# Routing of a two-layer mixture-of-experts tower as one unrolled pipeline, its norms inside the attentions, and a last scatter into the output

**Profiler page.** One profiled execution on the slowest core, in us unless ns is written; L12 is line 12 of the kernel. 1 busy time (PEld: TensorE's weight loads), 2 busy tenths in 40 slices (PEclk: granted clock), 3 DMA queues, 4 the chain that ended last, 5 costly groups with the idle time before them and its releaser, 6 DMA issues. The chain is left out here.

```text
span 2276.0 us, 32655 instructions
## 1 busy us (share of the span) xinstructions
PE 1871.2 (82%) x10332; PEld 1316.5 (58%) x10332; DVE 1352.6 (59%) x3222; ACT 763.1 (34%) x1465; POOL 996.6 (44%) x744
## 2 busy tenths in 40 slices
PE   0488888896558893799999999999984479999995
PEld 0366666674346683455555655556544367777774
DVE  3455555562365764588888889887663444444442
ACT  0034444453212431354444445444430002222221
POOL 7422222210124343577576675755441044444442
PEclk9889999998657997799999999999996559999998
DMA  3122221221212221000000000000004212222222
GB/s 99 28 57 43 43 43 42 44 44 55 71 57 61 75 91 61 25 4 22 15 8 19 5 22 12 11 1 1 1 1 208 92 33 36 37 39 38 38 38 74
DMA packets 68578, 96.25 MB, mean 42 GB/s; under 512 B 12893, under 2 KB 53250, under 8 KB 67267
## 3 DMA queue, kind: packets, MB, share of 16 engines
q1 hardware_dynamic: 46004, 63.35, 9.7%
q0 software_dynamic: 21648, 30.69, 6.5%
q10 hardware_dynamic: 768, 0.20, 0.0%
HBM read 51.19 MB, written 26.87 MB: 34 GB/s over the span
## 5 line engine op out<-in xcount | busy, mean ns | idle before, releaser
L304 DVE CUSTOM_DVE_ANT_0 a_junk<-a_scores,attn0.causal_wide 128x128 f32<-128x128 f32 (+3 forms) x384 | 180.9, 488 | 192.4 <-PE a_scores L576 191.5
L912 POOL TENSOR_TENSOR c_sums<-c_sums,c_probs 128x1024 f32<-128x1024 f32 x96 | 229.5, 2391 | 118.1 <-ACT c_probs L969 115.8
L969 ACT ACTIVATE c_probs<-c_turned 128x1024 f32<-128x1024 f32 x192 | 197.0, 1026 | 226.1 <-PE c_turned L1112 226.1
L746 DVE TENSOR_REDUCE c_nmax<-c_scores 128x2 f32<-128x1024 f32 x192 | 230.4, 1200 | 68.1 <-PE c_scores L1098 66.4
L428 ACT ACTIVATE a_probs<-a_turned 128x512 f32<-128x512 f32 (+3 forms) x384 | 162.6, 441 | 209.1 <-PE a_turned L590 203.3
L1545 POOL DMA_INDIRECT ffn_acc<-ffn_y,ffn_order x71 | 112.6, 1586 | 195.5 <-ACT ffn_y L1643 189.6
L1536 POOL DMA_INDIRECT ffn_x<-ffn_src,ffn_order x142 | 137.7, 970 | 128.6 <-DVE ffn_weight L1598 85.8
L772 DVE RECIPROCAL c_den<-c_den 128x128 f32<-128x128 f32 x192 | 179.4, 939 | 13.1 <-ACT c_den L1007 12.9
L1136 PE MATMUL c_y_ps<-c_probs,c_v 128*64 128x512 f32 x768 | 183.5, 598 | 0.2 <-ACT c_y L1009 0.2
L912 POOL TENSOR_TENSOR c_sums<-c_probs 128x1024 f32<-128x1024 f32 x48 | 113.9, 2373 | 127.2 <-ACT c_probs L969 127.1
L1577 DVE COPY ffn_mxTa<-ffn_mxT_ps 128x128 f32<-128x128 f32 x142 | 41.2, 290 | 215.1 <-PE ffn_mxT_ps L1664 215.1
(11 more groups left out here) (290 smaller groups left out, 4383.0 us busy)
## 6 DMA issues: line engine op xcount, KB each, us to landing
ffn_y<-ffn_y SPq DMA_DIRECT2D x71, 96.0 KB
ffn_src<-ffn_xn_all SPq DMA_DIRECT2D x16, 392.0 KB, 5.5
a_k_stack<-a_hi SPq DMA_DIRECT2D x48, 128.0 KB, 3.1
a_q_stack<-a_hi SPq DMA_DIRECT2D x96, 64.0 KB, 2.8
ffn1.up<-in_L_up SPq DMA_DIRECT2D x1, 4608.0 KB, 27.8
a_k_stack<-a_lo SPq DMA_DIRECT2D x24, 128.0 KB, 3.1
a_q_stack<-a_lo SPq DMA_DIRECT2D x48, 64.0 KB, 2.2
c_z<-ffn_src SPq DMA_DIRECT2D x8, 384.0 KB, 3.2
```

Of the source, the lines that this page charges most:

```text
L304: nc.vector.tensor_tensor_reduce(junk[:, m % 2, 0:(q + 1) * P], rows_ps[:, m % 2, 0:(q + 1) * P], w["causal_wide"][:, (T - 1 - q) * P:T * ...
L746: nc.vector.tensor_reduce(nmax[:, u % 2, t:t + T + 1:T], rows_ps[:, :, :], AX, ALU.max).then_inc(s["max_done"], 1)
L912: nc.gpsimd.tensor_tensor(total, before, probs[:, u % 2, j, :, :], ALU.add).then_inc(s["summed"], 1)
L969: nc.scalar.activation(probs[:, u % 2, j, :, :], cols_ps[:, :, :], ACT.Exp, scale=D1 ** -0.5).then_inc(s["exp_done"], 1)
```

**Old kernel.**

| what | value |
|---|---|
| profiled execution, its time | 2277.82 us |
| its span | 2276.0 us |
| TensorE busy (granted clock 0.908 on the mean) | 1871.2 us, 82% |
| VectorE busy | 1352.6 us, 59% |
| ScalarE busy | 763.1 us, 34% |
| GpSimd busy | 996.6 us, 44% |
| 1000 to 1050 us (second attention) | TensorE busy 48.81 us of 50, VectorE 43.76, GpSimd 31.05, clock 1.00 |
| 1740 to 1800 us (second routing) | TensorE busy 41.01 us of 60, VectorE 13.13, clock 0.59 |
| 1800 to 1820 us (second routing) | TensorE busy 2.08 us of 20, VectorE 16.63, clock 0.50 |

**Computes.**

```python
h = tok(x)
h = h + L0_attn(layernorm(h))          # 12 heads of 16, causal, rope
h = h + L0_ffn(layernorm(h))           # router: gelu(x@w1+b1)@w2+b2 -> softmax -> top 2 of 8
                                       # experts of width 256; then layernorm(x + moe)*gamma + beta
h = h + L1_attn(layernorm(h))          # 12 heads of 64
h = h + L1_ffn(layernorm(h))           # router: x@router.T -> softmax -> top 2 of 8, experts of width 768
```

**Modification.**

`route` and `assign` become one function, `dispatch`. The layernorm ahead of the experts moves into the attentions' pipelines (`leave_...`): moments on VectorE, root and normalisation on GpSimd (the last sequence's on VectorE), in place in `hid`; the residual goes to DRAM before (`keep_rows`: to `ffn_acc` in the first layer, to `out` in the second) and the normalised rows after (`send_rows`). The second attention therefore reads the residual back from DRAM. `dispatch` is one block, unrolled over sequences, without a loop or barriers inside: TensorE turns sequence n, gates sequence n - 1 and scores n - 2; the top 2 are taken from the logits by rounds of eight tiles, and the exponential acts on the sorted values later. The prefix sum over tiles is done by products, and products of counts and of marks are in the rounded type (F32R). Weights are loaded inside that block; two barriers before the experts go. The last scatter adds into `out`, which has 128 spare rows more, and the copy of `ffn_acc` to `out` goes.

```diff
@@ second_attention (the first attention has the same)
+                def leave_stats(q, ts):
+                    wait_taken(dve, ("O", (q, ts.start // 2)))
+                    for t in ts:
+                        nc.vector.bn_stats(stats2[:, t, :], hid[:, q * T + t, :]).then_inc(s["stats2_done"], 1)
...
+                def leave_last(q):
...
+                        nc.vector.tensor_scalar(hid[:, q * T + t, :], hid[:, q * T + t, :], mv2[:, t, 0:1],
+                                                rstd2[:, t:t + 1], ALU.subtract, ALU.mult).then_inc(s["normed2"], 1)
...
+                def leave_norm(q, ts):
+                    pool.wait_ge(s["rstd2_done"], 2 * q + 2)
+                    pool.wait_ge(kept, 16 * (BATCH + q + 1))
+                    for t in ts:
+                        nc.gpsimd.tensor_scalar(hid[:, q * T + t, :], hid[:, q * T + t, :], mv2[:, t, 0:1],
+                                                rstd2[:, t:t + 1], ALU.subtract, ALU.mult).then_inc(s["normed2"], 1)
...
+                def keep_rows(q):
+                    wait_taken(sp, ("O", (q, 0)))
+                    wait_taken(sp, ("O", (q, 1)))
+                    sp.wait_ge(kept, 16 * (BATCH + q))
+                    sp.dma_start(acc[q * SEQ:(q + 1) * SEQ, :].rearrange("(t p) c -> p t c", p=P),
+                                 hid[:, q * T:(q + 1) * T, :]).then_inc(kept, 16)
...
@@ dispatch, in place of route and assign
-        with nc.Fori(0, ALL // R) as r:
...
-                cur, d = 0, 1
-                while d < ALL:
-                    chain(nc.vector.tensor_copy(run[:, 1 - cur, 0:d, :], run[:, cur, 0:d, :]))
-                    chain(nc.vector.tensor_tensor(run[:, 1 - cur, d:ALL, :], run[:, cur, d:ALL, :],
-                                                  run[:, cur, 0:ALL - d, :], ALU.add))
-                    cur, d = 1 - cur, 2 * d
...
+                for r in range(ROUNDS):
+                    choose(r)
...
+                for n in range(BATCH + 4):
+                    if n < BATCH:
+                        turn(n)
...
+                    if first_layer and 0 <= n - 1 < BATCH:
+                        gate(n - 1)
+                    if 0 <= n - 1 - first_layer < BATCH:
+                        score(n - 1 - first_layer)
+                    r, odd = divmod(n - 5, G // T)
+                    if not odd and 0 <= r < ROUNDS:
+                        count(r)
...
+                def count(r):
+                    pe.wait_ge(s["marked"], r + 1)
+                    for t in range(r * G, (r + 1) * G):
+                        nc.tensor.matmul(ps_c[:, t * E:(t + 1) * E], before[:, :], both[:, t, :], start=False, stop=False)
+                        ins = nc.tensor.matmul(ps_c[:, (t + 1) * E:(ALL + 1) * E], ones[:, :],
+                                               both[:, t:t + 1, :].broadcast_to([P, ALL - t, E]), start=False,
+                                               stop=(t == ALL - 1))
...
-                        ins = nc.tensor.matmul(order_ps[:, 0:SLOT_TILES], rank_mark[:, c % 2, i, :],
-                                               tile_mark[:, c % 2, i, :], start=(c == 0 and i == 0),
+                        ins = nc.tensor.matmul(order_ps, rank_mark[:, c % 2, i, :], numbered_mark[:, c % 2, i, :],
+                                               start=(c == 0 and i == 0),
...
@@ experts
-            nc.vector.memset(xTb[0:CB, :, :], 0.0)
-            nc.all_engine_barrier()
-            nc.vector.memset(xTb[0:1, :, :], 1.0)
-            nc.all_engine_barrier()
...
-                    for g in range(BATCH):
-                        part = slice(g * SEQ, (g + 1) * SEQ)
-                        sp.dma_start(out[part, :], acc[part, :]).then_inc(stored, 16)
-                    sp.wait_ge(stored, 16 * BATCH)
```

More of the change, by code:

```diff
@@ L202, in first_attention @@
     turn_of = {use: i // BANKS + 1 for i, use in enumerate(order)}
-    first, last = -66, max(filled_at) + 2
+    first, last = -66, SEQ_STEPS * (BATCH - 1) + 82
+    src, acc, kept, rows_sent = scratch["src"], scratch["acc"], scratch["kept"], scratch["rows_sent"]
     def uses(step, *kinds):
@@ L365, in _ @@
                         moments(q)
-                wait_taken(dve, ("O", (BATCH - 1, 1)))
+                    for half in range(2):
+                        if (q := seq_at(n, 66 + half)) is not None:
+                            leave_stats(q, range(2 * half, 2 * half + 2))
+                    if (q := seq_at(n, 68)) is not None:
+                        leave_moments(q)
+                    if seq_at(n, 74) == BATCH - 1:
+                        leave_last(BATCH - 1)
+                dve.wait_ge(s["normed2"], T * BATCH)
             @block.gpsimd
@@ L418, in _ @@
                             copy_ones(q)
+                    if (q := seq_at(n, 69)) is not None:
+                        leave_root(q)
+                    for t in range(T):
+                        if (q := seq_at(n, 74 + t)) is not None and q < BATCH - 1:
+                            leave_norm(q, range(t, t + 1))
             @block.scalar
@@ L655, in second_attention @@
     turn_of = {use: i // BANKS + 1 for i, use in enumerate(order)}
-    first, last = -48, max(filled_at) + 2
+    first, last = -48, SEQ_STEPS * (BATCH - 1) + 49
+    src, rows_sent, kept = scratch["src"], scratch["rows_sent"], scratch["kept"]
+    earlier, acc = scratch["acc"], out
     def uses(step, *kinds):
@@ L865, in _ @@
                         moments(q)
-                wait_taken(dve, ("O", (BATCH - 1, 1)))
+                    for half in range(2):
+                        if (q := seq_at(n, 33 + half)) is not None:
+                            leave_stats(q, range(2 * half, 2 * half + 2))
+                    if (q := seq_at(n, 35)) is not None:
+                        leave_moments(q)
+                    if seq_at(n, 40) == BATCH - 1:
+                        leave_last(BATCH - 1)
+                dve.wait_ge(s["normed2"], T * BATCH)
             @block.gpsimd
@@ L960, in _ @@
                         add_bias(q)
+                    if (q := seq_at(n, 36)) is not None:
+                        leave_root(q)
+                    for half in range(2):
+                        if (q := seq_at(n, 40 + T * half)) is not None and q < BATCH - 1:
+                            leave_norm(q, range(2 * half, 2 * half + 2))
             @block.scalar
@@ L1276, in sb @@
             return ctx.enter_context(nc.sbuf_tensor(f"{tag}_{name}", shape, dt))
-        s = signals(nc, ctx, tag + "assign", """step shifted exp_done marked counts_in_psum weighed
-            tile_found rank_marked tile_marked numbered""")
-        e = sb("probs", [P, ALL, E])
-        top, norm = sb("top", [P, ALL]), sb("norm", [P, ALL])
+        s = signals(nc, ctx, tag + "dispatch", """step xT_in_psum xTa_done xTb_done ones_in gate_in_psum gate_done
+            logits_in_psum logits_taken marked consts_in count_begun counted shifted exp_done weighed tile_found rank_marked
+            tile_marked numbered""")
+        xTa, xTb = sb("xTa", [P, 2, SEQ]), sb("xTb", [CB, 2, SEQ])
+        gT = sb("gT", [GATE_HID + 1, 2, SEQ])
+        before, ones = sb("before", [P, P], F32R), sb("ones", [P, P], F32R)
+        logits, e = sb("logits", [P, ALL, E]), sb("e", [P, ALL, E])
         best, where, wheref = sb("best", [P, ALL, 8]), sb("where", [P, ALL, 8], U32), sb("wheref", [P, ALL, 8])
         pick = sb("pick", [P, 2, ALL, E])
-        both, tmp = sb("both", [P, ALL, E]), sb("tmp", [P, ALL, E])
-        run = sb("run", [P, 2, ALL, E])
-        full = sb("full", [P, E, ALL])
+        both = sb("both", [P, ALL + 1, E], F32R)
+        run, tmp = sb("run", [P, ALL, E]), sb("tmp", [P, 2, ALL, E])
+        norm, shares, gap = sb("norm", [P, ALL]), sb("shares", [P, ALL, 2]), sb("gap", [P, ALL])
+        extra = sb("extra", [P, ALL, 4])
         tiles, first, last = sb("tiles", [P, E]), sb("first", [P, E]), sb("last", [P, E])
@@ L1307, in chain, with choose @@
                     dve.wait_ge(s["step"], n)
-                chain(nc.vector.tensor_reduce(top[:, :], logits[:, :, :], AX, ALU.max))
-                nc.vector.tensor_tensor(e[:, :, :], logits[:, :, :], top[:, :].unsqueeze(2).broadcast_to(wide),
+                def choose(r):
+                    part = slice(r * G, (r + 1) * G)
+                    some = [P, G, E]
+                    dve.wait_ge(s["logits_in_psum"], G // T * (r + 1))
+                    nc.vector.tensor_copy(logits[:, part, :], ps_l[:, r % 2, 0:G * E].rearrange("p (t e) -> p t e", t=G)
+                                          ).then_inc(s["logits_taken"], 1)
+                    dve.wait_ge(s["logits_taken"], r + 1)
+                    for t in range(r * G, (r + 1) * G):
+                        ins = nc.vector.max(best[:, t, :], logits[:, t, :])
+                    chain(ins)
+                    for t in range(r * G, (r + 1) * G):
+                        ins = nc.vector.max_index(where[:, t, :], best[:, t, :], logits[:, t, :])
```

(94 more changed lines are left out.)

465 lines of the change are left out of this document (204 added, 261 removed).

**Predicted.** No engine was taken to be full around the change, and the routings' new pipelines to be TensorE-bound. Gains and costs of 50 + 34 + 14 + 4 - 4 = 98 us gave 2180 us, between 2140 and 2222.

**Outcome.** The edit saved 5.2% of the run time.

The changed kernel takes 2162.1 us (median of four runs, 2158.52 to 2163.8), the kernel before beside it 2280.31 us: ratio 0.9482, 95% interval 0.946 to 0.9503. That is 118 us less; the spans of the two profiled executions, 2276.0 and 2161.6 us, differ by 114.4.

What follows compares the result with a forecast made beforehand.

Steps and rivals of the forecast that it cites:

- Norms, barriers and the pipeline: Both routings, from last residual through the looped part: about 59 us for 90 and 62 for 81, a gain of 50 us.
- the assumption on the clock: TensorE-bound pipelines of the routings: 45 us in the second, 48 in the first, the clock rising part of the way.
- the fixed part: Left exposed in each routing beside the pipeline: the last sequence's norm, about 9 us, and one boundary, about 5.
- Index arithmetic: In each routing, losing the prefix sum and taking the exponential later saves about 10 us.
- Marks: In each routing, rounded marks become VectorE's and GpSimd's, some 2.6 us a chunk for 3.4: 7 us less.
- Closing copy: At the kernel's end, without the copy: traffic of 10 us and a gap of 4 before it go, 14 in all.
- Barriers before the experts: Ahead of the experts, fewer barriers give 4 us.
- Norms inside the attentions: Added GpSimd normalisations and VectorE moments in both attentions: a cost of 4 us for both, the second having TensorE near full.
- The strong way to a slower kernel: Norm work, about 6.5 us per sequence, stalls attentions in all 16 sequences (104 us): about 2285 us; slower given 0.03.

**Why the prediction was right.**

The kernel was forecast at 2180 us (2140 to 2222) and took 2162.1. The plan held: the serial work between the full stages went, and little was paid for it. One term, the norms, barriers and pipeline, was mis-sized by 16.5 us, and inside it the assumption on the clock failed.

**The main cause of the outcome** is that serial work which no other work covered left the two routings: the pass of norms over all 32 tiles, the barriers of a four-round loop, three quarters of the choice of the experts, and a prefix sum of small VectorE instructions. From the last residual of an attention to the first experts' tile the first routing went from 143.2 to 83.9 us and the second from 151.5 to 104.6, 106 of the 114 us between the traces. Two parts of it were measured by undoing them alone. With the norms back behind the attentions the kernel took 2201.9 us, 40 more; with the rounds of eight tiles no longer overlapping, 2194.8 us, 33 more.

**Norms, barriers and the pipeline: forecast 50 us, measured 66.5.** This is the mis-sized step. The forecast took the pipeline of a routing to be TensorE-bound, 45 us in the second and 48 us in the first, "since the clock should rise part of the way". It is TensorE-bound in both, but the clock did not rise part of the way in either. In the first it was 0.89 over the first 13 us and 1.00 (2.4 GHz) from then on, and the pipeline took 36.5 us. In the second it stayed at 0.50 (1.2 GHz), and it took 53.5, with TensorE busy all the time. Rounds of eight tiles there take 13.3 us with the counts. Before, they took 13.6 without them, with TensorE busy for 31.4 of 40.9 us at a clock of 0.63. What overlap filled, the lower clock took back: without overlap that routing grew by 5 us only, the first by 25. The two errors, 11.5 us to the good and 8.5 to the bad, nearly cancel, and that is luck. What is left is the fixed part: 14 us had been set aside in each routing, 9 for the last sequence's norm and 5 for the boundary. The norm took 4.6 us in both (from the last residual, at 558.59 and 1655.09, to the last normalised row), and with the boundary it came to 5.9 us in the first and 9.4 in the second, 12.7 less. With these the term comes from 50 to 66. The size of the fixed part was read from both traces and not tested by itself.

**That the second clock is made by TensorE's own work** was shown by one more edit. With the second router's scores as two products of 512 columns and four of 8 per sequence, in place of eight of 8, the clock there was 0.83, the stretch to the last logits fell from 62.9 to 51.1 us, and the kernel took 2148.0 us, 14 less. At equal clock the new form is the longer one (5.4 us a sequence against 4.0), so the gain is the clock's. It is not chance either: in three edits that left this pipeline alone the clock there was 0.50 again. In both kernels weights were at first being loaded at about 400 GB/s, and in the changed kernel the clock stayed at 0.50 after that traffic had stopped, so traffic is not what holds it down. The Trainium skill, page "TensorE: Matmul & The Clock Gate", section "What's actually happening", says that the gate follows how busy TensorE has been, and that it opens after sustained activity. By that rule alone the second pipeline would have run at full clock; the trace disagrees, with 53 us of almost unbroken busy time at 0.50, and the measurement decides. Which feature of the work counts was not isolated.

**Index arithmetic: forecast 20 us, measured 24.** From the last logits to the first mark it takes 11.0 us, against 23.3 and 22.8. The forecast named the prefix sum and the later exponential. In the second routing these gave 4.3 of the 11.7 us: 3.6 of prefix sum and 2.4 of arithmetic ahead of the choice went, and 1.7 more is spent waiting for TensorE's counts, under which the exponential now lies. The larger part, 5.6 us, is the choice of the experts, which the forecast did not name. It took 8.3 us for all 32 tiles in one piece; now three of its four rounds lie under the pipeline, and 2.7 us are left. The last 1.8 are shorter arithmetic ahead of the marks. So the size was near, and the reason for half of it was missing.

**Marks: forecast 14 us, measured 12.7 in the traces.** TensorE's pace of 3.41 us a chunk (the marks of eight tiles for one of their two experts) gave way to 2.76; 2.6 had been said, as VectorE's and GpSimd's. The 2.76 is a ring of all three engines over two buffers: 1.29 us of VectorE's mark, 2.06 of GpSimd's product, 1.92 of TensorE's products and 0.24 between them are 5.51 us for two chunks. The forecast's 8 x 0.42 us for TensorE before comes to the right pace by a chance of the numbers: a chunk there was 16 records of 0.42 us, each starting 0.21 us after the one before. With the marks' products unrounded again the pace was 3.41 us and the kernel took 2173.2 us, 11 more.

**Closing copy: forecast 14 us, measured 11.8.** The end now comes 7.0 us after the last scatter is issued, against 18.9. With the copy alone put back the kernel took 2173.8 us.

**Barriers before the experts: forecast 4 us, measured 3.** This is read from the two traces and was not undone alone.

**Norms inside the attentions: forecast a cost of 4 us, measured 3.8** for all that changed between the routings. With the norms taken out again that stretch was 6 us shorter in its trace, so that the rest of the change seems to have won about 2 there; traces of this stretch scatter by almost 8 us, so the split is not settled, and that 3.8 meets the forecast of 4 may be luck. The first attention lost nothing: its last residual comes at 559.3 us before and 559.2 after. The strong way to a slower kernel, all 6.5 us per sequence of added norm work on the attentions' path, would have shown 52 us in the second attention; it is ruled out.

The parts that were undone alone add up to 95 us (40, 33, 11, 12). They are not additive. Rounds apart also contain the choice of the experts, which before came after them, and they change the clock. The index arithmetic was not undone by itself; its 24 us are read from the two traces.

**What to carry to other kernels.**

Look between the full stages first. A pass that needs all rows (moments, a sort, a prefix sum) and stands behind a stage that finishes its rows one group at a time can run inside that stage, on an engine with room: 40 of the 118 us came from moving it, its cost inside the stage already taken off. And before counting on a pipeline to be TensorE-bound, read the granted clock of the products it will consist of. If it is low and they have few columns, try the wide operand on the moving side, even if the result must be turned back; here that took 14 us off the kernel.

**What the runs showed of the hardware that was not expected.**

A TensorE that is never idle can stay at 1.2 GHz. In the changed kernel's second routing, transposes (FP32, 128 columns, eight per sequence), eight products of 8 columns and small products of counts followed one another without a pause, at 0.50 of full speed for 53 us.

The same instructions in another order did somewhat better. In the run in which the rounds of a routing did not overlap, 16 transposes stood in a row ahead of the 16 score products of each round, and the clock of the last three rounds was 0.60. TensorE's timeline of that run (start us, length us, instruction, count):

```profile
1692.79 0.59 PE L1527 MATMUL ffn_logits_ps<-ffn1.router_b,ffn_xTb 64*128 64x8 f32 x2
1693.32 0.40 PE L1526 MATMUL ffn_logits_ps<-ffn1.router_a,ffn_xTa 128*128 128x8 f32 x2
1693.64 0.39 PE L1527 MATMUL ffn_logits_ps<-ffn1.router_b,ffn_xTb 64*128 64x8 f32 x2
...
1696.81 0.59 PE L1527 MATMUL ffn_logits_ps<-ffn1.router_b,ffn_xTb 64*128 64x8 f32 x2
1697.33 0.59 PE L1526 MATMUL ffn_logits_ps<-ffn1.router_a,ffn_xTa 128*128 128x8 f32 x2
...
1706.35 0.42 PE L1494 MATMUL ffn_xT_a<-ident,hid 128*128 128x128 f32 x1
1706.56 0.42 PE L1495 MATMUL ffn_xT_b<-ident,hid 128*64 128x128 f32 x1
...
1707.12 0.27 PE L1494 MATMUL ffn_xT_a<-ident,hid 128*128 128x128 f32 x1
1707.23 0.27 PE L1495 MATMUL ffn_xT_b<-ident,hid 128*64 128x128 f32 x1
```

A pair of 8-column instructions starts 0.53 us after the one before, then 0.32 us (the clock has risen), and at the end of the first round 0.52 us again. In the second round the clock rose within the transposes themselves, which started 0.21 us and then 0.11 us apart, and fell again in the scores; the third and fourth rounds did the same. The opening alone does not decide it. The changed kernel's second routing starts with the same instructions at the same distances (16 transposes, one product of 264 columns between them, then scores), and there the clock did not rise:

```profile
1668.40 0.59 PE L1525 MATMUL ffn_logits_ps<-ffn1.router_b,ffn_xTb 64*128 64x8 f32 x2
1668.93 0.59 PE L1524 MATMUL ffn_logits_ps<-ffn1.router_a,ffn_xTa 128*128 128x8 f32 x2
```

What decided between the two is open. The Trainium skill, page "TensorE: Matmul & The Clock Gate", section "Part 4: PE-mode transpose", says of transposes in one kernel that the full clock doesn't engage for them. The traces here disagree for these FP32 ones, as the step from 0.21 to 0.11 us came within a row of them.

In the changed kernel's first routing, with wide products in between, the narrow ones (four products per sequence) did not lower the clock from 578 to 601 us, where it was 1.00. In the run with the norms behind the attention the same code had 0.84 over its last 26 us, so such a stretch can differ between kernels that have it alike. The run with the second router's scores made wide also lost its clock near the end, in the products of counts at 1695 us, and the last pair of wide products did not bring it back.

VectorE's mark of 576 columns takes 0.76 us where GpSimd is idle beside it: so at the first mark of a routing, and at all but the second when the marks' products are unrounded. It takes 1.29 us where GpSimd's product on the neighbouring marks is still at work for its first 0.67 us, and 1.70 us where that product covers its first 1.09 us (1729.85 to 1731.91 us, the mark starting at 1730.82). So VectorE's instruction seems to get on little while GpSimd's runs; this is read from the overlaps and was not isolated. If the mark took 0.76 us throughout, the ring of two chunks would be 4.98 us, an estimate of 2.5 us a chunk in place of 2.76.
